# A decoder layer: the first loads regrouped and reordered, five warm-up products in place of nine

**Trace summary.** One profiled execution on the slowest core, in us unless ns is written; L12 is line 12 of the kernel. 1 busy time (PEld: TensorE's weight loads), 2 busy tenths in 40 slices (PEclk: granted clock), 3 DMA queues, 4 the chain that ended last, 5 costly groups with the idle time before them and its releaser, 6 DMA issues.

```text
span 163.8 us, 2634 instructions
## 1 busy us (share of the span) xinstructions
PE 147.8 (90%) x867; PEld 107.3 (66%) x867; DVE 98.7 (60%) x276; ACT 95.4 (58%) x193; POOL 75.0 (46%) x112
## 2 busy tenths in 40 slices
PE   7999978777999999999979969999999999999650
PEld 2778666544755855859746847887687888888420
DVE  0288898995253243053468577666565766666773
ACT  3384736957634037473996577665465666666821
POOL 8704960499996100000336354665306666666300
PEclk9999999655555557999999999999999999999998
DMA  4759960000000000043013304330431344440022
GB/s 139 202 148 352 414 207 4 4 0 0 4 0 0 4 0 0 12 132 124 0 66 138 122 4 146 117 119 0 140 130 64 116 119 131 122 132 25 2 64 64
DMA packets 9433, 14.59 MB, mean 89 GB/s; under 512 B 1566, under 2 KB 4398, under 8 KB 9164
## 3 DMA queue, kind: packets, MB, share of 16 engines
q1 hardware_dynamic: 9132, 13.90, 26.6%
q10 hardware_dynamic: 288, 0.52, 1.1%
HBM read 13.84 MB, written 0.59 MB: 88 GB/s over the span
## 4 chain that ended last, share of the span: by engine, by line
PE 47%; issue 16%; DVE 13%; POOL 13%; DMA 5%; ACT 2%; POOLq 1%; DVEq 0%
POOL ek L795 13%; DMA pT<-comb_d 4%; PE bank L642 3%; PE bank L502 3%; PE bank L530 3%; PE bank L644 3%; PE bank L643 3%; PE bank L327 2%; PE bank L334 2%; PE bank L515 2%; PE bank L462 2%; PE bank L653 2%; PE bank L655 2%; PE bank L654 2%; DVE st L847 2%
## 5 line engine op out<-in xcount | busy, mean ns | idle before, releaser
L795 POOL TENSOR_TENSOR ek<-ek,pT 128x512 f32<-128x512 f32 x30 | 38.7, 1290 | 61.2 <-ACT ek L1069 61.2
L1032 DVE SCALAR_TENSOR_TENSOR bank<-bank,b_sb,ek 128x512 f32<-128x512 f32 x34 | 25.8, 758 | 22.1 <-POOL ek L795 18.8
L1069 ACT ACTIVATE ek<-bank,b_sb 128x512 f32<-128x512 f32 x34 | 23.4, 688 | 20.7 <-PE bank L644 20.4
L642 PE MATMUL bank<-x2hi,w1hi 128*128 128x512 f32 x68 | 27.8, 408 | 3.0 <-DVE alo L1037 3.0
L644 PE MATMUL bank<-x2hi,w1lo 128*128 128x512 f32 x68 | 26.8, 394 | 0.0
L643 PE MATMUL bank<-x2lo,w1hi 128*128 128x512 f32 x68 | 26.7, 393 | 0.0
L1037 DVE SCALAR_TENSOR_TENSOR alo<-bank,mult_sb,stacks 128x512 fp32r<-128x512 f32 x34 | 25.3, 743 | 1.0 <-ACT stacks L1069 0.9
L1069 ACT ACTIVATE stacks<-bank,mult_sb 128x512 fp32r<-128x512 f32 x34 | 23.4, 687 | 3.8 <-DVE bank L1032 1.9
L642 PEld LDWEIGHTS bank<-x2hi,w1hi 128*128 128x128 f32 x68 | 12.8, 188 | 8.6 <-DVE alo L1037 4.6
L653 PE MATMUL bank<-stacks,w2hi 128*128 128x512 f32 x34 | 13.8, 405 | 1.2 <-DVE alo L1037 1.1
L644 PEld LDWEIGHTS bank<-x2hi,w1lo 128*128 128x128 f32 x68 | 12.8, 188 | 2.9
(11 more groups left out here) (185 smaller groups left out, 257.0 us busy)
## 6 DMA issues: line engine op xcount, KB each, us to landing
pT<-comb_d SPq DMA_DIRECT2D x30, 256.0 KB, 3.2
early<-w1T_d SPq DMA_DIRECT2D x1, 1536.0 KB, 7.3
late<-w2T_d SPq DMA_DIRECT2D x1, 1088.0 KB, 7.0
early<-w1T_d SPq DMA_DIRECT2D x1, 640.0 KB, 4.3
early<-xT_d ACTq DMA_DIRECT2D x2, 256.0 KB, 4.3
x_sb<-x_d SPq DMA_DIRECT2D x1, 512.0 KB, 9.4
out_d<-y SPq DMA_DIRECT2D x4, 128.0 KB, 1.8
wA_sb<-wA_d SPq DMA_DIRECT2D x1, 256.0 KB, 3.8
```

The source lines that it names most:

```text
L642: mm(bk[:], w1hi[:, u, c], x2hi[:, s, :], start=True, stop=False)
L795: pool.tensor_tensor(gl[:, n % 2, :], gl[:, n % 2, :], comb_bc[:, s, e % UPL, :], ALU.mult).then_inc(S["gc_ready"], 1)
L1032: dve.scalar_tensor_tensor(out=bank[HBANK[n % 3]][:], in0=bank[HBANK[n % 3]][:], scalar=b1_sb[:, u, 0:1], in1=gl[:, n % 2, :], op0=add_, o ...
L1069: return nc.scalar.activation(out, in_, f, **kw)
```

**Starting point.**

- time, median of 2 runs: 167.86 us (166.41 and 169.31)
- profiled execution: 165.47 us, span 163.8 us
- busy: PE 147.8 us (90%), DVE 98.7 (60%), ACT 95.4 (58%), POOL 75.0 (46%)
- chain that ended last: PE 47%, issue 16%, DVE 13%, POOL 13%, DMA 5%
- GB/s in the first six slices of 4.1 us: 139, 202, 148, 352, 414, 207

**Reference program.**

```python
q, k, v = phi(x @ Wq.T), phi(x @ Wk.T), x @ Wv.T      # phi = elu + 1, 16 heads of 8
kv = einsum('bhnd,bhne->bhde', k, v)
out = (q @ kv) / (q . sum_n k + 1e-6)
x = layernorm(x + out @ Wo.T + bo)
kh, vh, qh = ctx @ Wk2 + bk, ctx @ Wv2 + bv, x @ Wq2 + bq   # cross-attention
```

**Modification.** The weights come in three loads (k and v, then q, then o), the first batch's tokens in two (two tiles, then two more), and the second batch's tokens go to SP's queue. The load of x stands ahead of the broadcasts, those of bv and boX after the o weights and wv. The loads of bqs and bks have a semaphore of their own, for which ACT now waits; POOL and DVE wait for the three broadcasts. The products on the cleared buffer are five in place of nine. The q products wait for a semaphore that the q and the o load both raise.

```diff
-WARM = 9
+WARM = 5
         @block.sync
-            sp.dma_start(wA_sb[:], wA).then_inc(S["ld_wA"], 16)
+            sp.dma_start(wA_sb[:, D:3 * D], wA[:, D:3 * D]).then_inc(S["ld_wA"], 16)
+            sp.dma_start(xT_sb[:, N:2 * N], xT[:, N:2 * N]).then_inc(S["ld_xT1"], 16)
+            sp.dma_start(wA_sb[:, 0:D], wA[:, 0:D]).then_inc(S["ld_wq"], 16)
             sp.dma_start(ctx_sb[:], ctxT).then_inc(S["ld_ctx"], 16)
+            sp.dma_start(wks_sb[:], wks).then_inc(S["ld_wks"], 16)
+            sp.dma_start(bqk_sb[:, 0, :], bqs).then_inc(S["ld_bqk"], 16)
+            sp.dma_start(bqk_sb[:, 1, :], bks).then_inc(S["ld_bqk"], 16)
+            sp.dma_start(x_sb[:], x.rearrange("b (k p) d -> p (b k) d", p=P)).then_inc(S["ld_x"], 16)
+            sp.dma_start(bo_bc[:, 0, :], boA.partition_broadcast(P)).then_inc(S["ld_bias"], 16)
+            sp.dma_start(wA_sb[:, 3 * D:4 * D], wA[:, 3 * D:4 * D]).then_inc(S["ld_wq"], 16)
             sp.dma_start(wv_sb[:], wv).then_inc(S["ld_wv"], 16)
-            sp.dma_start(wks_sb[:], wks).then_inc(S["ld_wks"], 16)
-            sp.dma_start(bqk_sb[:, 0, :], bqs).then_inc(S["ld_bias"], 16)
-            sp.dma_start(bqk_sb[:, 1, :], bks).then_inc(S["ld_bias"], 16)
-            for i, v in enumerate((boA, bv, boX)):
-                sp.dma_start(bo_bc[:, i, :], v.partition_broadcast(P)).then_inc(S["ld_bias"], 16)
-            sp.dma_start(x_sb[:], x.rearrange("b (k p) d -> p (b k) d", p=P)).then_inc(S["ld_x"], 16)
+            sp.dma_start(bo_bc[:, 1, :], bv.partition_broadcast(P)).then_inc(S["ld_bias"], 16)
+            sp.dma_start(bo_bc[:, 2, :], boX.partition_broadcast(P)).then_inc(S["ld_bias"], 16)
             sp.dma_start(wqs_sb[:], wqs).then_inc(S["ld_wqs"], 16)
...
         @block.tensor
             for t in range(NT):
+                if t == 2:
+                    pe.wait_ge(S["ld_xTh"], 16)
                 if t == TPB:
                     pe.wait_ge(S["ld_xT1"], 16)
...
+            pe.wait_ge(S["ld_wq"], 32)
             for b in range(B):
                 mm(bank[4 + b][:], wA_sb[:, 0:D], xT_sb[:, b * N:(b + 1) * N], start=True, stop=True).then_inc(S["q_mm"], 1)
...
         @block.gpsimd
-            pool.wait_ge(S["ld_bias"], 80)
+            pool.wait_ge(S["ld_bias"], 48)
...
         @block.vector
-            dve.wait_ge(S["ld_bias"], 80)
+            dve.wait_ge(S["ld_bias"], 48)
...
         @block.scalar
-            for b in range(B):
-                act.dma_start(xT_sb[:, b * N:(b + 1) * N], xT[:, b * N:(b + 1) * N]).then_inc(S[f"ld_xT{b}"], 16)
+            act.dma_start(xT_sb[:, 0:2 * P], xT[:, 0:2 * P]).then_inc(S["ld_xT0"], 16)
+            act.dma_start(xT_sb[:, 2 * P:N], xT[:, 2 * P:N]).then_inc(S["ld_xTh"], 16)
...
-            act.wait_ge(S["ld_bias"], 80)
+            act.wait_ge(S["ld_bqk"], 32)
```

More of the change, by code:

```diff
@@ L190, in build @@
                  "num_mm den_ready rden_ready o_ready oT_mm oT_ready wo_mm xb_ready y_ready st_done mv_ready lnv_done "
-                 "rstd_ready nmr_ready x1_ready x1a_ready x1b_ready vx_mm vx_ready va_ready mean_mm mean_ready mvbc_ready cb_mm cb_ready "
+                 "rstd_ready nmr_ready x1_ready x1a_ready x1b_ready vx_mm vx_ready va_ready mean_mm ld_wq mvbc_ready cb_mm cb_ready "
                  "kst_mm kst_full kst_his ks_ready qst_mm qst_full qst_his qs_ready x1T_mm x1T_ready "
@@ L197, in build @@
                  "w1hi_ready w1lo_ready w2hi_ready w2lo_ready g_mm h_mm gelu_done gc_ready a_ready ahi_ready alo_ready fc2_mm "
-                 "yT_ready yt_mm y3_ready st3_done mv3_ready lnv3_done rstd3_ready res_ready stored").split()
+                 "ld_bqk yt_mm ld_xTh st3_done mv3_ready lnv3_done rstd3_ready res_ready stored").split()
         S = {n: sem(n) for n in names}
```

**Effect.** Change in run time: +1.3%.

The changed kernel took 169.77 us (median of 11 runs, 167.07 to 174.17) beside 167.86 us (10 runs) for the one before: 1.0129 times as long, 95% interval 1.0071 to 1.0188. Executions of the kernel before fall into two groups some 3 us apart, those with a mean granted TensorE clock of 0.873 or more and the slower ones with 0.872 or less, the same line parts the executions of the other kernels, and the ratios take in only the executions within 1.5% of each kernel's fastest.

What follows compares the result with a forecast made beforehand. One PE chain up to about 17 us was taken to bound the kernel; the q products' later start, +0.4 us, swallowed the start's gain, so about 167.4 us became 167.8 us, range 165.9 to 169.8 us.

Steps and rivals of the forecast that it cites:

- the one term that made up the sum: Start of the q products, held by the output projection's weights: 9.3 us expected in place of 8.85 us, +0.4 us.
- The start: First k/v product waits for 256 KB in place of 512 KB: 0.6 us less, beginning about 4.35 in place of 4.96 us.
- The clock: k/v products behind five cleared-buffer products: one more at 1.2 GHz in the likeliest case, +0.4 us.
- The wait for the o weights: q products wait for output weights landing just behind boA (8.7 to 9.5 us): start 9.3 us, +0.4 us, swallowing the start's gain.
- Slower by 2 to 3 us: Clock at 1.2 GHz through most k/v products, output weights landing near 11 us: 170.5 us; chance of slower 0.08.
- One chain, and nothing later touched: Up to about 17 us one PE chain: moving the first k/v or q product moves the end by as much.
- The tokens for the residual: Bias sum on POOL, begun at 14.60 us before: the tokens' earlier issue gives nothing, since it still waits for three broadcasts.

**Why the prediction was right and wrong.**

It said 167.8 us, 0.4 us more than before, and the kernel took 169.77 us, 1.013 times the time before and 2.2 us more by the mean of 17 executions. The direction was right, and so was the load that the q products wait for. The step that failed is the landing of the o weights: 9.3 us was expected, 10.92 us was measured, and as the wait for them sets the start of the q products, the one term that made up the sum, +0.4 us, was +2.1 us.

**Main cause.** The q products wait for the o weights, which they do not read and which landed at 10.92 us, so they started at 11.0 us in place of 8.85 us in both traces of the changed kernel, of 168.45 and 170.94 us. With the wait for the o weights taken out of the q products, or the o weights' load moved forward in the queue, they started at 8.61 to 10.28 us, and the time fell from 2.4 us above before (1.9 to 3.1) to 0.65 us (0.2 to 1.0), where executions with alike granted clocks are compared. A second cause lies under the first: with five warm-up products TensorE's clock rises late, and the k/v products took 6.00 us in place of 4.06 us in the trace of 168.45 us. With both taken away (nine warm-up products, the o load moved forward) the kernel took 0.998 times the time before. With nine warm-up products and the wait left it took 1.031 times (1.011 to 1.051), and five warm-up products alone made the kernel before 1.012 times as long.

**The start**: right in direction, small in size. It was to gain 0.6 us by waiting for 256 KB in place of 512 KB; the first k/v product started at 3.86 and 4.00 us, 1.0 to 1.1 us earlier. The wait took that gain, as was foreseen.

**The clock**: this term was too small as well. One more slow product, 0.4 us, was allowed for. In the eight traces of kernels with five products the k/v products took 4.17, 4.69, 4.96, 5.50, 6.00, 6.20, 6.28 and 6.40 us, and in the three with nine 3.62, 4.06 and 4.21 us; before took 4.06. In the change itself the late clock hid under the wait, since TensorE still idled 0.96 us behind 6.00 us of k/v products. The Trainium skill (TensorE: Matmul & The Clock Gate, What's actually happening) says that the array's clock starts low, rises once the array has been busy, and does so at a moment that differs between executions of one kernel; the changed kernel's 4.17 and 6.00 us in two executions agree.

**The wait for the o weights**: foreseen, and missed by 1.6 us. The forecast put boA at 8.7 to 9.5 us and the o weights just behind it, at 9.3 us. boA came at 9.9 us and the o weights 1.05 us later. The tokens ahead of both had been reckoned at 400 GB/s, or 1.3 us, near what the page of before shows from 12 to 20 us (352 and 414 GB/s); its first three slices, up to 12 us, show 139, 202 and 148 GB/s, and the changed kernel moved only 55 to 121 GB/s from 8 to 11 us. What makes that stretch slow, the tokens or the broadcast of boA, no run parts. Behind the q weights, ahead of the context and the tokens, 64 KB pieces landed in 3.2 us and not 5.7 us. The Trainium skill (DMA: Bandwidth & Descriptors, Issuing engines are not separate DMA queues) says that loads issued by different engines run on the same DMA engines and interleave. No run here changes only which engine issues a load; what the two landing times show is the place within one queue.

**Slower by 2 to 3 us, named as the strongest way to be wrong**: the clock low through most k/v products and the o weights landing near 11 us. Both happened, at 6.00 us and 10.92 us, and the kernel was 2.0 to 2.4 us slower by the means. The forecast had the mechanism and gave it too little weight.

**One chain, and nothing later touched**: this held only roughly, and only between executions with as much time at the lower clock (34.1 us, before and in the trace of 168.45 us): there the q products are 2.1 us later, the first output projection 2.2 us and the end 2.9 us. In an execution of the changed kernel in which the q products waited only for their own weights, they started at 8.61 us, 0.24 us earlier than before, and yet it took 171.22 us: the clock was at its lower level for 47.8 us in the middle of the kernel, where the traced execution of before had 34.1 us. This differs between executions of every kernel and hardly with the change: 9 of its 17 executions have a mean granted clock of 0.872 or less, and 35 of the 71 of before lie in the group of 169.3 us and above. What was not in the forecast at all is that a long wait takes the clock down: where the k/v products were quick, TensorE idled 3.0 us, its granted clock fell to 0.50 right behind that, and the q products took 3.20 us in place of 1.88.

**The tokens for the residual**: right in the outcome, not in the reason. The bias sum was still to wait for the three broadcasts. They had landed at 14.5 us; the sum on POOL started at 15.74 us in place of 14.60 us, released by VectorE's work for the numerator, which had moved with the chain.

**What stays open.** With the wait for the o weights taken out of the q products the kernel took 1.012 times the time before (0 of 16 executions under 167.2 us); with their load moved forward it took 0.995 times (5 of 16 under 166.0 us). The two ratios count executions with different granted clocks, and with alike granted clocks the two kernels are 0.6 us (0.0 to 1.1) and 0.7 us (0.1 to 1.3) above before, so no difference is shown. Open is the price of the late clock in the changed kernel: 1.0 us (0.4 to 1.6) between nine and five warm-up products with the wait gone, by executions with alike clocks, but nothing by the ratios. Open too is whether the idle ahead of the first load or the smaller number of products makes the clock rise late.

**What to carry to other kernels.**

When a load is split so that the first product needs less, give each later consumer a semaphore for its own piece: one shared counter made the q products wait for a weight that they don't read, at the back of the queue. Before warm-up products are cut, look at what stands right behind their last one; in these kernels five in place of nine made the first real products up to 2.3 us longer, and nine, which ran on until 5.07 us, left an earlier landing without use. No run tried a number between. A wait must be read as a floor: what is gained ahead of it is lost in it. And where a kernel's time falls into groups, look at the granted clock over the whole span before a difference is put down to the change.

**What the hardware showed.**

- The rows' granted clock read 1.00 in the first 10 us of every trace, also where products ran at half rate. The traces' own records of the clock begin only at 4.2 to 10.2 us and go with the end of the slow products: in the changed kernel at 4.84 us where the k/v products took 4.17 us, and at 8.68 us where they took 6.00. Eight k/v products took 6.00 us in a stretch with a granted clock of 1.00 and 3.62 us in another; at the start of a kernel the products' own durations tell the clock, and that column does not.
- Behind an idle stretch of 3.0 us in TensorE (8.03 to 11.04 us) the granted clock fell to 0.50 (0.83 in the mean from 11 to 12 us, 0.50 from 12 to 15 us) and came back near 15 us. Around the end of one of 3.26 us (8.15 to 11.40 us) it fell at 11.0 us and came back at 14.4 us, and behind one of 0.96 us it stayed at 1.00 up to 32.6 us.
- The 64 KB loads issued right behind the tokens (boA, the o weights, wv) took 5.2 to 5.8 us to land in the change's traces, and 64 KB pieces near the front of the same queue 3.2 us.
- Ahead of the last slices of every trace the granted clock was 0.50 for 34.1 to 47.8 us in all. From the start of the q products to the end took 154.9 to 156.4 us in the six traces with 34.1 or 37.5 us of it, and 158.2 to 162.2 us in the five with 41.0 to 47.8 us.
